# Order of the work at the two starts of attention in a four-layer graph kernel

**Trace summary.** How to read it: one execution, slowest core, us unless ns; L and a number is a source line. 1 busy time by engine, 2 the same in 40 slices (tenths; PEclk the granted TensorE clock), 3 DMA queues, 4 the chain that set the end, 5 groups by cost and what they waited for, 6 DMA issues and landing times.

```text
span 372.7 us, 7604 instructions; the slowest of 8 cores (371.0 to 372.7 us)
## 1 busy us (share of the span) xinstructions
PE 344.3 (92%) x2496; PEld 296.5 (80%) x2496; DVE 268.5 (72%) x1074; ACT 217.9 (58%) x722; POOL 175.6 (47%) x250
## 2 busy tenths in 40 slices
PE   2797899998999999999999999999999879999986
PEld 1586787877788998989899898889978657878864
DVE  3827686889868887777676667777735584869994
ACT  3445996998444445455574433646423388959871
POOL 2231467786723555653655433575603017426662
PEclk9999999999999999999999999999999969999999
DMA  7741016121000041040032040013002000000101
GB/s 187 205 150 66 1 32 144 62 64 38 31 0 2 1 117 54 2 128 0 2 80 92 0 128 1 1 19 89 2 0 65 1 2 1 2 22 23 45 24 63
DMA packets 13078, 18.11 MB, mean 49 GB/s; under 512 B 880, under 2 KB 13040, under 8 KB 13040
## 3 DMA queue, kind: packets, MB, share of 16 engines
q1 hardware_dynamic: 12896, 17.44, 16.6%
q10 hardware_dynamic: 144, 0.20, 0.1%
HBM read 16.06 MB, written 1.57 MB: 47 GB/s over the span
## 4 chain that ended last, share of the span: by engine, by line
PE 76%; DVE 9%; ACT 7%; issue 3%; DMA 2%; POOL 2%; SPq 0%; POOLq 0%; DVEq 0%
PE bank L337 18%; PE bank L339 17%; PE bank L338 17%; PE bank L582 5%; PE bank L597 4%; PE bank L595 4%; PE bank L471 4%; ACT probs L710 3%; DVE probs L1059 3%; PE bank L450 2%; DMA weights<-weight 2%; PE bank L485 2%; PE bank L573 2%; DVE row_abs L1069 2%; ACT probsT L719 2%
## 5 line engine op out<-in xcount | busy, mean ns | idle before, releaser
L337 PE MATMUL bank<-weights_high,odd_high 128*128 128x384 f32 x240 | 91.0, 379 | 0.0
L338 PE MATMUL bank<-weights_low,odd_high 128*128 128x384 f32 x240 | 80.4, 335 | 0.0
L710 ACT ACTIVATE probs<-probs,neg_row_max 128x128 f32<-128x128 f32 x192 | 74.8, 401 | 7.8 <-DVE row_abs L1069 7.8
L926 POOL TENSOR_TENSOR probs<-probs,inv_kept 128x512 f32<-128x512 f32 x44 | 45.6, 1063 | 60.0 <-DVE inv_kept L1077 60.0
L339 PE MATMUL bank<-weights_high,odd_high 128*128 128x384 f32 x216 | 72.6, 336 | 0.0
L337 PEld LDWEIGHTS bank<-weights_high,odd_high 128*128 128x128 f32 x240 | 45.3, 189 | 3.2 <-issue 0.2
L338 PEld LDWEIGHTS bank<-weights_low,odd_high 128*128 128x128 f32 x240 | 45.3, 189 | 3.0
L1059 DVE CUSTOM_DVE_ANT_0 probs<-adj,bank 128x128 f32<-128x128 f32 x192 | 43.5, 282 | 2.8 <-PE bank L450 2.5
L339 PEld LDWEIGHTS bank<-weights_high,odd_high 128*128 128x128 f32 x216 | 40.5, 188 | 0.0
L1176 DVE TENSOR_TENSOR qT<-bank,vectors 128x384 f32<-128x384 f32 x48 | 26.6, 555 | 18.1 <-PE bank L339 18.1
L710 ACT ACTIVATION_READ_ACCUMULATOR probs<-probs,neg_row_max 128x1 f32 x192 | 38.0, 198 | 0.0
(11 more groups left out here) (107 smaller groups left out, 829.6 us busy)
## 6 DMA issues: line engine op xcount, KB each, us to landing
weights<-weight SPq DMA_DIRECT2D x17, 576.0 KB, 5.0
vectors<-vector SPq DMA_DIRECT2D x19, 192.0 KB, 8.0
x<-x_in SPq DMA_DIRECT2D x8, 192.0 KB, 7.3
y_out<-x SPq DMA_DIRECT2D x8, 192.0 KB, 1.9
adj<-adj_in SPq DMA_DIRECT2D x2, 256.0 KB, 11.7
consts<-consts_in ACTq DMA_DIRECT2D x1, 192.0 KB, 3.5
```

The lines of the kernel that those rows point to most:

```text
L337: pe.matmul(to, left_high, right_high, start=c == 0, stop=False)
L338: pe.matmul(to, left_high, right_low, start=False, stop=False)
L710: ins = act.activation(probs[:, a % 2, h], probs[:, a % 2, h], ACT.Exp, scale=-1.0, bias=neg_row_max[:, a % 2, h:h + 1], accum_out=row_sum ...
L926: pool.tensor_tensor(probs[:, a % 2, at], probs[:, a % 2, at], inv_kept[:, a % 2, at].unsqueeze(2).to_broadcast([128, PER_CHUNK, NODES]), ...
```

**Old kernel.**

| | before |
|---|---|
| time, median of 3 runs | 374.9 us (374.88 to 375.02) |
| profiled execution: time | 374.79 us |
| profiled execution: span of the slowest core | 372.7 us (cores 371.0 to 372.7) |
| PE busy | 344.3 us (92%) |
| DVE busy | 268.5 us (72%) |
| ACT busy | 217.9 us (58%) |
| POOL busy | 175.6 us (47%) |
| mean granted clock | 0.991 on seven cores, 0.999 on one |

**Reference program.**

```
h = max(layernorm(x), 0);  x = x + attention(h, adj, adj)     # pass 0, 12 heads of 32 features
h = max(layernorm(x), 0);  x = x + graph_conv(h, adj)         # pass 1
h = max(layernorm(x), 0);  x = x + two graph_conv layers      # passes 2 and 3
h = max(layernorm(x), 0);  x = x + attention(h, adj)          # pass 4
# attention: q, k, v = h@Wq.T, h@Wk.T, h@Wv.T + bv
#            p = softmax(q k^T * scale + bias);  out = (p v) @ Wo.T + bo
# graph_conv: a = softmax(h h^T / sqrt(d)) * adj, rows divided by their sum
#            ctx = upper(a)(h Wl) + diag(a)(h Ws) + lower(a)(h Wr); layernorm, relu
# x: 64 graphs x 128 nodes x 384 features, float32; adj: 64 x 128 x 128
```

**Change tried.** In both starts the second group's h is transposed earlier: in the first pass ahead of everything, in the last pass between the two value projections. In the first pass a query chunk goes ahead of the second graph's scores; in the last the queries stand behind them. ScalarE and VectorE take the same order, and the list of bank uses follows. At the end of the last convolution ScalarE squares the mixed rows ahead of the second key copy, and normalises a graph between the second and third key copies. In the last pass the last graph is squared and normalised ahead of the first exponentials. At the very beginning weight 2 is rounded behind the normalisation of graphs 4 to 7 instead of ahead of it.

```diff
--- before.py
+++ after.py
@@ -203,7 +203,8 @@
         def uses_of_pair(late):
             first = [] if late else ([("h", 0, 2)] + [("q", 0, m) for m in range(CHUNKS)]
                                      + [("k", 0, m) for m in range(CHUNKS)])
-            begin = [("v", 0, 0), ("v", 1, 0), ("h", 1, 2)] + [("q", 1, m) for m in range(CHUNKS)]
+            begin = ([("v", 0, 0), ("h", 1, 2), ("v", 1, 0)] if late else [("h", 1, 2), ("v", 0, 0), ("v", 1, 0)])
+            begin += [("q", 1, m) for m in range(CHUNKS)]
             steps = []
             for t in range(GRAPHS):
                 steps += [("t", t, m) for m in range(CHUNKS)]
@@ -504,13 +505,24 @@
             def start_attention(a0):
 
                 n = a0 // GROUP + 1
-                scores(a0)
-                project_v(a0)
-                project_v(a0 + 1)
-                scores(a0 + 1)
-                for c in range(CHUNKS):
-                    transpose_h(n, c)
-                for m in range(CHUNKS):
+                if a0 == 0:
+                    for c in range(CHUNKS):
+                        transpose_h(n, c)
+                    scores(a0)
+                    project_v(a0)
+                    project_v(a0 + 1)
+                    project_q(n, 0)
+                    scores(a0 + 1)
+                else:
+
+                    scores(a0)
+                    project_v(a0)
+                    for c in range(CHUNKS):
+                        transpose_h(n, c)
+                    project_v(a0 + 1)
+                    scores(a0 + 1)
+                    project_q(n, 0)
+                for m in range(1, CHUNKS):
                     project_q(n, m)
 
             def attention_step(a):
@@ -729,16 +741,24 @@
 
             def start_attention(a0):
                 n = a0 // GROUP + 1
-                exponentials(a0, 0)
-                if n == 3:
+                if a0 == 0:
+                    for c in range(CHUNKS):
+                        round_hT(n, c)
+                    exponentials(a0, 0)
+                    exponentials(a0, 1)
+                    exponentials(a0, 2)
+                    keep_q(n, 0)
+                    exponentials(a0 + 1, 0)
+                else:
                     square_x(FIRST_LATE)
                     normalise_of_step(FIRST_LATE)
-                exponentials(a0, 1)
-                for c in range(CHUNKS):
-                    round_hT(n, c)
-                exponentials(a0, 2)
-                exponentials(a0 + 1, 0)
-                keep_q(n, 0)
+                    exponentials(a0, 0)
+                    for c in range(CHUNKS):
+                        round_hT(n, c)
+                    exponentials(a0, 1)
+                    exponentials(a0, 2)
+                    exponentials(a0 + 1, 0)
+                    keep_q(n, 0)
                 exponentials(a0 + 1, 1)
                 keep_q(n, 1)
                 exponentials(a0 + 1, 2)
@@ -840,10 +860,10 @@
                 if c + 1 < CONVS and u in SPLIT_IN_STEP:
                     round_weight(SPLIT_IN_STEP[u])
                 if c + 1 == CONVS:
+                    square_out(c)
                     keep_k(2, 1)
+                    normalise_of_step(u)
                     keep_k(2, 2)
-                    square_out(c)
-                    normalise_of_step(u)
 
             act.dma_start(consts[:], consts_in).then_inc(consts_loaded, 16)
             for b in range(GROUP):
@@ -854,9 +874,9 @@
             round_weight(1)
             for m in range(CHUNKS):
                 keep_q(0, m)
-            round_weight(2)
             for b in range(GROUP, GRAPHS):
                 normalise(b, b)
+            round_weight(2)
             start_attention(0)
             for a in range(GRAPHS):
                 attention_step(a, a)
@@ -1111,18 +1131,30 @@
 
             def start_attention(a0):
                 n = a0 // GROUP + 1
-                add_bias(a0, 0)
-                find_abs(a0, 0)
-                add_bias(a0, 1)
-                keep_v(a0)
-                add_bias(a0, 2)
-                find_abs(a0, 1)
-                keep_v(a0 + 1)
-                find_abs(a0, 2)
+                if a0 == 0:
+                    for c in range(CHUNKS):
+                        split_hT(n, c)
+                    add_bias(a0, 0)
+                    find_abs(a0, 0)
+                    add_bias(a0, 1)
+                    find_abs(a0, 1)
+                    keep_v(a0)
+                    add_bias(a0, 2)
+                    find_abs(a0, 2)
+                    keep_v(a0 + 1)
+                else:
+                    add_bias(a0, 0)
+                    find_abs(a0, 0)
+                    add_bias(a0, 1)
+                    keep_v(a0)
+                    add_bias(a0, 2)
+                    for c in range(CHUNKS):
+                        split_hT(n, c)
+                    find_abs(a0, 1)
+                    find_abs(a0, 2)
+                    keep_v(a0 + 1)
                 add_bias(a0 + 1, 0)
                 find_abs(a0 + 1, 0)
-                for c in range(CHUNKS):
-                    split_hT(n, c)
                 add_bias(a0 + 1, 1)
                 find_abs(a0 + 1, 1)
                 add_bias(a0 + 1, 2)
```

**Effect.** Change in run time: -0.87%.

The kernel took 371.64 us (median of 4 runs, 370.73 to 372.32) beside 374.89 us before (4 runs, 374.61 to 375.02): ratio 0.9913, 95% interval 0.9891 to 0.9935, 3.25 us or 0.9% less.

What follows compares the result with a forecast made beforehand. TensorE was taken as busy for most of the span, with both attention starts held by VectorE and ScalarE. Late 3.0 us plus early 0.7 us made 3.7 us, off 374.9 giving 371.2 us, range 369.4 to 373.4.

Steps and rivals of the forecast that it cites:

- The early squaring: End of the last convolution: squaring straight after the mixed rows frees the result about 3.5 us earlier, score additions 1.6 us sooner.
- The new late order: Late attention start: h transposed at about 295 rather than 301, first query product near 299.5, ScalarE done about 3 us early.
- a new stall of 1.7 us: Late attention start: ScalarE waits about 1.7 us between exponentials, as h splits stand ahead of two maxima.
- The late term: Late attention start: ScalarE leaves it near 310.0, gaining 3.0 us, less than TensorE's 4.5 us.
- The early term: Early attention start: with h first, 0.7 us gained, though the first exponentials come about 0.4 us later.
- one query copy moves into ScalarE's idle time: Early attention start: one query copy was to fill ScalarE's idle time, within the 0.7 us counted as gained.
- The forecast's way to a slower kernel: Both starts: exponentials delayed about 1 us each, half-clock stretch moved onto full products costing 2 us; 377.3 us, slower 0.07.

**Why the prediction was right in size and wrong in its split.**

The forecast was 371.2 us, made of 3.0 us won in the late start of attention and 0.7 us in the early one; 371.64 us was measured, 3.25 us below the 374.89 us before. The sign and the sum held. The split did not: the late start gave more than its 3.0 us and the early one gave nothing, and that the two misses offset each other to within 0.5 us was luck.

**The main cause.** The late start won all of it. With the last mixed rows of the convolutions squared ahead of the second key copy, the last graph normalised ahead of the first exponentials and h transposed between the two value projections, and the early start left as it was, the kernel took 371.10 us, 3.5 us below the 374.59 us of the kernel before in the same set of runs. The time from the first late scores to the first transposed probabilities fell from 19.4 to 19.9 us on seven cores (17.8 us on the eighth) to 14.9 or 15.0 us on all. The early start alone made the kernel slower, 375.69 us against 374.59 us.

**The early squaring.** The forecast was that the convolution's result comes about 3.5 us sooner and the first score additions 1.6 us sooner. The rows were squared 4.00 us ahead of the scores instead of 0.20 us, so 3.8 us sooner, and the additions came 1.53 us sooner behind the scores (1.12 instead of 2.65 us). With the squaring alone moved the kernel took 373.57 us, 1.0 us off, and it shortened the late start on cores at full clock by 1.5 us.

**The new late order.** With h's transposes between the two value projections, the forecast was that the first query product starts 7.0 us behind the scores (299.5 against 292.46 us) and that ScalarE meets a new stall of 1.7 us. They were 6.9 and 1.59 us. But at full clock this order pays only together with the early squaring. With the order alone the kernel took 373.54 us, 1.05 us off, and by the stretches of one execution most of that came from cores whose half-clock stretch no longer held ScalarE; the last graph was normalised only at 297.47 us, and ScalarE's first exponentials waited behind it. On cores at full clock the start went from 17.76 to 16.24 us by the squaring, from 17.76 to 17.56 us by the order, and to 14.90 us by both. What both save is not the sum of the single savings (1.5 and 0.2 us make 1.7, not 2.9 us), as the new order has ScalarE wait for the normalised graph that the squaring brings forward. With both, the 1.39 us that ScalarE waits for that graph's scale and shift end before the first row maxima are found, and the exponentials start 0.03 us behind the maxima. The Trainium skill, page "PSUM — Partial Sum Buffer", section "Engine vs sequencer instructions", has the queues of ScalarE and VectorE strictly first in, first out. The trace of the order alone agrees: the first row maxima were there at 296.89 us, but the exponentials that need them started at 298.08 us, behind the normalisation of 297.47 us and its wait of 1.39 us.

**The late term was too small.** 3.0 us were forecast; the late part alone gave 3.5 us by the median of the runs, and the third query copy ended 3.9 us sooner behind the scores on the slowest core. The forecast knew of the half-clock stretch before but gave it no term of its own in the sum. Within one execution of the kernel before, seven cores at half clock for some 7 us ahead of and in the query products took 19.6 us on average where the core at full clock took 17.8 us, and on the slowest core ScalarE waited 1.03 us for a query product there, where on the core at full clock it did not wait. So of the 4.6 us won on a slow core 2.8 us are the shorter path and 1.8 us the clock. Behind the late start 0.3 to 0.7 us were given back: on the slowest core the next transposes of probabilities wait 0.48 us for the third query copy, which TensorE did not wait for before.

**The early term had the wrong sign.** 0.7 us were forecast as gained, with no term for a half-clock stretch there. From the key copy on, the first exponentials started 0.61 us later (4.62 against 4.01 us; 0.4 us were forecast) and the last query copy ended only 0.12 us sooner (17.31 against 17.43 us). The step that failed is that one query copy moves into ScalarE's idle time. The copy moved forward, but the idle time did not go: ScalarE waited 1.30 us for row maxima ahead of the second graph's exponentials, and 1.66 us in all behind its first exponentials, against 1.07 us before. The second graph's scores now stand behind a query product that itself waits 1.15 us for a bank, VectorE waits 1.32 us for them, and ScalarE's exponentials of the second graph start 0.34 us later behind the key copy (40.26 less 28.65 us, before 39.56 less 28.29 us). TensorE did reach the first transposes of probabilities 0.75 us sooner, but 0.45 us of that were gone before the first convolution: on a core at full clock its next transposes waited 0.38 us for the third query copy, which it had not waited for before. That left 0.3 us.

**The clock moved instead of going.** The forecast's way to a slower kernel had a half-clock stretch moved onto full products at a cost of 2 us. That happened, but in the other start: three of eight cores ran at 0.57 to 0.61 of the clock on average from 46 to 50 us, and took 49.0 us instead of 47.8 us from the first probabilities to the first convolution. It came in the two kernels with the new early start and in none of the profiled cores of the others. On those cores it cost 1.2 us, more than the 0.3 us that the early start had won, and the slowest core sets the time: with the early start alone moved the kernel took 1.1 us more than before, and in all ten runs the slowest core had the mean clock of 0.986 that the cores with this stretch have. The Trainium skill, page "TensorE: Matmul & The Clock Gate", section "What's actually happening", has the clock at 1.2 GHz or 2.4 GHz by how busy TensorE has been lately, with the moment of the change varying from run to run. The traces agree: the rows at half clock follow gaps (TensorE busy 0.64 of 2.00 us at 42 to 44 us), and cores with the same gaps in one execution fall or do not.

What stays open is the clock's exact share of the time. By the stretches of one execution it is 1.8 us on a core; but over 24 runs of the kernel before the cores at 0.991 average 371.8 us and those at 0.999 and above 370.9 to 371.1 us, only 0.8 us apart. Cores do not start alike (the last copy of the first keys begins at 27.0 to 28.4 us), and in the profiled execution the core that kept full clock began 0.9 us later than the mean of the others, and was 0.2 us slower behind the late start; these two take its span to only 0.6 us below theirs. Whether that holds for the other runs, and whether which cores fall hangs on their start, no run separates.

**What to carry to other kernels.**

When several engines meet in a start-up stretch, walk each queue and take the last to come out; moving work to an earlier place pays only if its input is there too, so two moves that were worth 1.0 us each alone were worth 3.5 us together. Before filling one engine's gap, look at where it will have its next one: a TensorE that finishes early and then waits can fall to half clock on products that do count. For a metric of the slowest core, count on how many cores such a stretch shows, since a gain of 0.3 us on most cores is lost when about one core in three loses 1.2 us.

**What the runs showed of the hardware.**

A half-clock stretch can cost up to 2.1 us or nothing, by what lies in it: over query products that ScalarE waits for it cost 1.7 to 2.1 us (1.5 us where the squaring alone had moved and the stretch was half as long), and over transposes and values that ScalarE did not wait for it cost 0.1 us or less (17.56 to 17.65 us on seven cores, 17.56 us on the core at full clock of the same execution). With the early start alone moved, one core was at half clock for some 3 us of the late start but had full clock again before the query products, and took 17.76 us like the core without a stretch. Which cores fell differed within one execution of the same instructions: in the late start seven of eight before and one of eight with the squaring alone, in the early one three of eight after the change. And lengths between two events agree between cores at equal clock to 0.2 us in 200 us, where the spans of eight cores, all at clock 1.000, differ by up to 2.1 us (367.1 to 369.2 us) and the start of the last copy of the first keys by as much (27.1 to 29.2 us); so stretches counted from an event inside show a change of 0.3 us that spans do not.
